# Attention products and transposes of a graph-attention kernel as 64-row tiles of the TensorE array

## The chip, the cores and the metric

The kernel runs on one core of a Trainium2 chip. The metric is the time on the device, in microseconds, of one execution; of three runs of the kernel before the median is 1093.37 us, the lowest 1090.95 and the highest 1093.93.

## What is computed

128 graphs of 64 nodes with 384 features each go through two attention layers. Each layer is followed by a residual sum or gate and a norm over the features. Everything is float32.

```python
def layer0(x, adj):                       # 6 heads of 64, dot-product attention under the graph's mask
    q, k, v = heads(x @ Wq + bq), heads(x @ Wk + bk), heads(x @ Wv + bv)
    scores = einsum('bhqd,bhkd->bhqk', q, k) / sqrt(64)
    probs = softmax(scores + where(adj, 0.0, NEG)[:, None])
    return merge(einsum('bhqk,bhkd->bhqd', probs, v)) @ Wf + bf

def layer1(x, adj):                       # 12 heads of 32, additive attention
    h = einsum('bnd,ade->bane', x, W)
    th = tanh(h)
    attn = th @ w_src + swapaxes(th @ w_dst, 2, 3)
    attn = where(attn >= 0, attn, 0.2 * attn)
    attn = softmax(where(adj[:, None], attn, -999.0))
    out = elu(merge(einsum('banm,bame->bane', attn, h) + b))
    gate = sigmoid(x @ H_w.T + H_b)
    return gate * out + (1 - gate) * x

x = layernorm(x + layer0(x, adj))
x = layernorm(x + layer1(x, adj))
```

## The kernel before

**Tiles.** The 8192 tokens are worked in 32 chunks of C = 256 tokens, that is four graphs of N = 64. A chunk is G = 2 groups of P = 128 tokens (two graphs each), and the 384 features are KT = 3 tiles of 128. Activations stand either by token (`x1`, `h`, `v`: tokens in the partitions) or by feature (`qT`, `kT`, `x1T`, `thT`, `z`, `ch`: features in the partitions), and TensorE's transposes turn one into the other.

**Order.** Each of the five engines runs a program of its own that is written out by hand, with semaphores between them. `step(T, par, on)` is one round: it works on up to five chunks at once, the chunk T - k being in its stage k (`on(k)` says if there is one). A round's work, by stage:

- stage 0: the q, k and v products (L712 to L714: each float32 product is three matmuls of split operands, high by high, high by low, low by high), the scores `qT` by `kT` (L784), and layer 0's mask and softmax on VectorE, GpSimdE and ScalarE;
- stage 1: transposes of the probabilities (L775) into bank 2 and 3, ScalarE's copies of them to `p0T` (L509), the context product `v` by `p0T` (L799), its copies to `ch` (ScalarE, L519) and the low part `cl` (VectorE, L639), the product with `wf`, the residual and the first norm;
- stage 2: `x1`'s transposes, the product with `w1` (for `h`), `h`'s copy (L526) and its transposes (L831), ScalarE's tanh to `thT` (L534), the gate's products (`hw`) with ScalarE's L545, and the logits' two halves (`w_terms` by `thT`), which ScalarE copies to `terms` (L550). SyncE writes `terms` to a scratch in DRAM and reads it back as `own_row` and, broadcast over partitions, as `nbr`;
- stage 3: layer 1's softmax over `a` = `nbr` + `own`: VectorE's L607 and GpSimdE's L404 make the sum, a half each, and leaky ReLU, mask, maximum, difference, exp, sum and division follow, spread over VectorE, GpSimdE and ScalarE; then the transposes of the probabilities (L855), their copies to `p1T` (ScalarE's L555, and for one half of the second group VectorE's L681), and the second context product `h` by `p1T` (L864);
- stage 4: elu (`el`, `u`), gating, `z` (L611), its transposes (L816), the second norm's statistics (VectorE, from L651), `rstd` and `shift` (GpSimdE, L395 to L427), and ScalarE's `res` (L539), which SyncE stores.

Six rounds are written out at the start and seven at the end, and a loop runs the 24 between, two at a time. TensorE's order in a round is: q and k products with `own_row`'s small transpose among them, `x1` transposes, v products, p0 transposes, scores, first context product, `w1`, z transposes, `wf`, h transposes, then the gate's three products with the terms and the two groups of p1 transposes among them, and the second context product.

**Zero-padded block diagonals.** A group holds two graphs, and attention doesn't cross graphs. In `p0T` and `p1T` a head's 128x128 block is zero off the two 64x64 diagonal blocks. The zeros are written once (L376, L377, two memsets on GpSimdE, counted by `s_const`), and the copies fill only the diagonal, so each copies 64 partitions:

```python
for b in range(2):
    r = slice(b * N, (b + 1) * N)
    act.activation(p0T[r, g, :, r], bank[2 + g][r, 0:J0 * P].rearrange("p (h q) -> p h q", q=N),
                   ACT.Copy).then_inc(s_t0_sb, 1)
```

A context product then contracts 128 tokens and writes 128 columns for each head. PSUM is eight banks; bank g of a pair belongs to group g.

## Time and profile before

| what | value |
|---|---|
| median of three runs | 1093.37 us |
| the runs | 1093.37, 1093.93, 1090.95 us |
| profiled execution, span | 1090.5 us |
| TensorE (PE) busy | 964.6 us, 88% |
| weight loads (PEld) busy | 882.2 us, 81% |
| VectorE (DVE) busy | 827.6 us, 76% |
| ScalarE (ACT) busy | 636.5 us, 58% |
| GpSimdE (POOL) busy | 592.9 us, 54% |
| moved by DMA | 70.47 MB |

One execution was profiled; its span is its own time from the first to the last instruction. PEld is the weight load of a matmul, which runs beside the matmul before it. A granted clock of 1.00 is TensorE at 2.4 GHz, 0.50 is 1.2 GHz.

In a timeline a line is: start in us from the span's start, busy time in us, engine, line of the kernel, operation, written tile <- read tiles (buffer numbers left out), for TensorE the part of the array (rows * columns), out <- in as partitions x elements, the number of instructions that stand together in the line, and in brackets for how many us the engine waited just before and for whom. The scores and the context products, which are not split, stand in the trace with two records for each instruction of the program. In the table of stretches PEclk is the granted clock, and the two columns behind it are the DMA engines' busy share and GB/s.

### The profile page before, as it was taken

Reading aid. Unit: us, or ns where it says so; the run is one execution under the profiler, and the core shown is the slowest. Engines: PE = TensorE matmul, PEld = TensorE weight load, DVE = VectorE, ACT = ScalarE, POOL = GpSimd, SP = SyncE. Lnnn points to the kernel's source line nnn. Section 1 sums busy time; section 2 is a strip of 40 time slices with the busy share of each in tenths; the row PEclk is TensorE's granted clock in tenths of the full one; section 3 lists DMA queues with packets and bytes.
Section 4 is the critical chain, followed back from the end, with each engine's and each line's share of the span. In section 5 each row is a group of like instructions: output and inputs, shape, how many; then the busy total and the mean of one; then the engine's idle time right before and its main releaser. Section 6 shows DMA issues by size and latency. Waiting matters only on the chain. (4 is left out here: it accounts for less than half of the span.)

```text
span 1090.5 us, 26731 instructions
## 1 busy us (share of the span) xinstructions
PE 964.6 (88%) x9574; PEld 882.2 (81%) x9574; DVE 827.6 (76%) x1325; ACT 636.5 (58%) x1320; POOL 592.9 (54%) x495
## 2 busy tenths in 40 slices
PE   5898999999999999999999999999999999995532
PEld 4898888888888888888888888889888888894522
DVE  3437877788888778888877778888877878887664
ACT  4355556566665666666656666665665666654432
POOL 2436645556665555556655556666555556654322
PEclk9999999999999999999999999999999999997775
DMA  7121222222112322221222332112222221111110
GB/s 207 55 57 35 64 62 78 78 77 75 41 52 60 76 76 76 76 57 41 69 61 76 76 76 74 40 53 71 65 76 76 76 67 36 50 32 48 46 46 29
DMA packets 62294, 70.47 MB, mean 65 GB/s; under 512 B 18096, under 2 KB 49968, under 8 KB 62256
## 3 DMA queue, kind: packets, MB, share of 16 engines
q1 hardware_dynamic: 62256, 69.96, 23.6%
q8 instruction: 24, 0.39, 0.1%
q14 instruction: 14, 0.11, 0.0%
HBM read 56.57 MB, written 13.37 MB: 64 GB/s over the span
## 5 line engine op out<-in xcount | busy, mean ns | idle before, releaser
L404 POOL TENSOR_TENSOR a<-nbr,own 128x768 f32<-128x768 f32 x32 | 68.7, 2148 | 296.5 <-DMA nbr<-terms_scratch 258.5
L412 POOL TENSOR_TENSOR a<-a,st 128x768 f32<-128x768 f32 x64 | 114.9, 1796 | 41.4 <-DVE st L623 41.4
L485 ACT ACTIVATE qT<-bank,bq_col 128x256 f32<-128x256 f32 x96 | 45.6, 475 | 123.1 <-PE bank L714 123.1
L712 PE MATMUL bank<-xh,wq_hi 128*128 128x256 f32 x288 | 87.2, 303 | 15.1 <-POOL xl L389 13.6
L586 DVE SCALAR_TENSOR_TENSOR u<-el,b_neg,bank 128x384 f32<-128x384 f32 x64 | 36.5, 612 | 84.2 <-ACT el L479 84.2
L464 ACT ACTIVATE a<-a 128x768 f32<-128x768 f32 x64 | 54.1, 845 | 76.8 <-POOL a L412 76.8
L408 POOL TENSOR_TENSOR x1l<-x1T,x1h 128x768 fp32r<-128x768 f32 x32 | 59.0, 1842 | 60.7 <-ACT x1T L497 60.7
L555 ACT ACTIVATE p1T<-bank 64x512 f32<-64x512 f32 (+1 forms) x192 | 89.0, 480 | 2.9 <-PE bank L855 0.4
L712 PE MATMUL bank<-x1h,hw_hi 128*128 128x256 f32 x288 | 88.6, 308 | 0.0
L714 PE MATMUL bank<-xh,wq_lo 128*128 128x256 f32 x288 | 80.8, 280 | 0.0
L713 PE MATMUL bank<-xl,wq_hi 128*128 128x256 f32 x288 | 80.7, 280 | 0.0
L713 PE MATMUL bank<-xl,wk_hi 128*128 128x256 f32 x288 | 80.6, 280 | 0.0
L712 PE MATMUL bank<-xh,wk_hi 128*128 128x256 f32 x288 | 80.6, 280 | 0.0
L714 PE MATMUL bank<-xh,wk_lo 128*128 128x256 f32 x288 | 80.6, 280 | 0.0
L713 PE MATMUL bank<-x1l,hw_hi 128*128 128x256 f32 x288 | 80.6, 280 | 0.0
L714 PE MATMUL bank<-x1h,hw_lo 128*128 128x256 f32 x288 | 80.5, 279 | 0.0
L712 PE MATMUL bank<-w_hi,x1h 128*128 128x384 f32 x192 | 68.7, 358 | 8.7 <-POOL x1l L408 8.7
L864 PE MATMUL bank<-p1T,h 128*32 128x128 f32 x1536 | 55.9, 281 | 23.1 <-ACT p1T L555 23.1
L620 DVE COPY_PREDICATED_SCALAR a<-no_edge,masked_val 128x768 f32 x64 | 69.7, 1089 | 6.1
L607 DVE TENSOR_TENSOR a<-nbr,own 128x768 f32<-128x768 f32 x32 | 31.7, 990 | 56.0 <-DMA nbr<-terms_scratch 48.0
L389 POOL TENSOR_TENSOR xl<-xt,xh 128x768 fp32r<-128x768 f32 x32 | 58.9, 1841 | 26.6 <-ACT xh L460 26.6
L712 PEld LDWEIGHTS bank<-xh,wq_hi 128*128 128x128 f32 x288 | 54.3, 189 | 22.7 <-issue 20.4
(128 smaller groups left out, 3404.5 us busy)
## 6 DMA issues: line engine op xcount, KB each, us to landing
nbr<-terms_scratch SPq DMA_DIRECT2D x64, 384.0 KB, 5.8
xt<-x_feat SPq DMA_DIRECT2D x32, 384.0 KB, 6.2
xtok<-x_tok SPq DMA_DIRECT2D x32, 384.0 KB, 5.5
out<-res SPq DMA_DIRECT2D x32, 384.0 KB, 2.5
adj<-adj_nodes SPq DMA_DIRECT2D x128, 16.0 KB, 5.0
terms_scratch<-terms SPq DMA_DIRECT2D x96, 8.0 KB
own_row<-terms_scratch SPq DMA_DIRECT2D x64, 6.0 KB
nbr<-wq SPq DMA_DIRECT2D x1, 576.0 KB, 4.5
```

The costliest lines, as they stand in the source:

```text
L389: pool.tensor_tensor(xl[i][:, :, :], xt[i][:, :, :], xh[i][:, :, :].bitcast(F32), ALU.subtract).then_inc(s_xl, 1)
L404: pool.tensor_tensor(a1_part(1), nbr_part(1 - par, 1), own_part(1), ALU.add).then_inc(s_add1b, 1)
L408: pool.tensor_tensor(x1l[:, :, :], x1T[par][:, :, :], x1h[:, :, :].bitcast(F32), ALU.subtract).then_inc(s_x1l, 1)
L412: pool.tensor_tensor(a1_part(part), a1_part(part), stat1(0, part), ALU.subtract).then_inc(s_sub1, 1)
L464: act.activation(a1_part(part), a1_part(part), ACT.Exp).then_inc(s_exp1, 1)
L485: act.activation(qT[:, m, :], b[:, 0:C], ACT.Identity, bias=bq_col[:, m:m + 1]).then_inc(s_qk_sb, 1)
L555: act.activation(out_ap, in_ap, ACT.Copy).then_inc((s_t1_sb, s_t1b_sb)[m], 1)
L620: dve.copy_predicated(a1[:, j, :], no_edge[:, :].unsqueeze(1).broadcast_to([P, J1 // 2, C]), masked_val[:, :].unsqueeze(2).broadcast_to([P ...
L712: pe.matmul(out_ap, lh, rh, start=(k == 0), stop=False)
L713: pe.matmul(out_ap, lh, rl, start=False, stop=False)
L714: mm = pe.matmul(out_ap, ll, rh, start=False, stop=(k == KT - 1))
L864: mm = pe.matmul(bank[2 + g][r:r + DH1, head // HEADS_PER_TILE * P:(head // HEADS_PER_TILE + 1) * P], h[prev][:, g, head * DH1:(head + 1) ...
```

## The change

**Transposes** (`flipped`, and the p0 loop that is like it). Before, a group of six (or three, twice) transposes turns 128x128 blocks with all rows of the array. After, each block of 128 rows is turned in two halves of 64 rows; the two halves are on two row tiles of the array and write 64 columns each, into two banks of a pair, one bank for each row tile. Six instructions of 128 columns become twelve of 64. A bank of a pair then holds one graph of each group where it held a group, and the operations that read it (`six`, `tokens_of`, `rows_of`) take runs of 64 elements.

**Scores.** The 24 products of 64x64 were issued group by group on two tiles (row half r into column half r). Now the two groups alternate, column half `half ^ g`, so that four products in a row lie on the four 64x64 tiles of the array; the row half decides the bank.

**Context products.** `p0T` and `p1T` hold the 64x64 blocks alone, with no zeros. A head of a group is two products, one for each graph, that contract 64 tokens and write 64 columns: 24 in place of 12 for the first layer (64 columns of the array each), 48 in place of 24 for the second (32 columns each). The row half (the graph) decides the bank.

**Copies.** `p0T` takes two full copies in place of four of 64 partitions, `p1T` four on ScalarE in place of six on ScalarE and two on VectorE. L681 goes, and the memsets L376 and L377 go.

**Waits.** Where TensorE and the readers of its banks waited for one group, they now wait for both groups, since a bank has both. `adj`, which holds the mask of layer 0, is arranged by the host for the new placing of the scores and is loaded by one DMA of 128 partitions in place of two of 64.

```diff
-        p0T = sb("p0T", [P, G, H0, P])
+        p0T = sb("p0T", [P, 2, 2, J0, N])
         st0 = [sb(f"st0_{i}", [P, 3, G, 2 * J0]) for i in range(2)]
-        ch = sb("ch", [P, G, KT, P], F32R)
-        cl = sb("cl", [P, G, KT, P], F32R)
+        ch = sb("ch", [P, KT, C], F32R)
+        cl = sb("cl", [P, KT, C], F32R)
...
-        p1T = sb("p1T", [P, G, H1, P])
+        p1T = sb("p1T", [P, G, 2, J1, N])
...
-        bank = [pb(f"bank{i}") for i in range(8)]
+        pair = [pb(f"pair{i}") for i in range(4)]
+        bank = [pair[i // 2][:, i % 2, :] for i in range(8)]
...
+        def rows_of(g):
+            return pair[3][:, :, g * KT * N:(g + 1) * KT * N].rearrange("p h (f n) -> p h f n", n=N)
+        def six(b):
+            return b[:, 0:KT * P].rearrange("p (s n) -> p s n", n=N)
+        def tokens_of(t, b):
+            return t[:, :, :].rearrange("p f (g b n) -> p (f g) b n", b=2, n=N)[:, :, b, :]
...
-                for half in range(2):
-                    sp.dma_start(adj[i][half * N:(half + 1) * N, :], adj_nodes[:, bass.ds(tok, C)]).then_inc(s_adj_in[i], 16)
+                sp.dma_start(adj[i][:, :], adj_heads[:, bass.ds(tok, C)]).then_inc(s_adj_in[i], 16)
...
-            pool.memset(p0T[:, :, :, :], 0.0).then_inc(s_const, 1)
-            pool.memset(p1T[:, :, :, :], 0.0).then_inc(s_const, 1)
...
-                        wait(act, s_t0, T, on, 1, 2, g + 1)
-                        wait(act, s_pv0, T, on, 2, 2, g + 1)
-                        for b in range(2):
-                            r = slice(b * N, (b + 1) * N)
-                            act.activation(p0T[r, g, :, r], bank[2 + g][r, 0:J0 * P].rearrange("p (h q) -> p h q", q=N),
-                                           ACT.Copy).then_inc(s_t0_sb, 1)
+                        wait(act, s_t0, T, on, 1, 1, 1)
+                        wait(act, s_pv0, T, on, 2, 1, 1)
+                        act.activation(p0T[:, g, :, :, :].rearrange("p h j n -> p (h j) n"), six(bank[2 + g]), ACT.Copy).then_inc(s_t0_sb, 1)
...
-                        act.activation(res[par][:, g, :], bank[6 + g][:, 0:D], ACT.Identity,
+                        act.activation(res[par][:, g, :].rearrange("p (f h n) -> p h f n", h=2, n=N), rows_of(g), ACT.Identity,
...
-                        wait(act, s_pv1, T, on, 4, 2, m + 1)
-                        for out_ap, in_ap in p1_blocks(m, (0, 1) if m == 0 else (0,)):
-                            act.activation(out_ap, in_ap, ACT.Copy).then_inc((s_t1_sb, s_t1b_sb)[m], 1)
+                        wait(act, s_pv1, T, on, 4, 1, 1)
+                        for half in range(2):
+                            act.activation(p1T[:, m, half, :, :], six(bank[4 + 2 * m + half]), ACT.Copy).then_inc((s_t1_sb, s_t1b_sb)[m], 1)
...
-                        dve.tensor_tensor(cl[:, g, :, :], head3(bank[6 + g]), ch[:, g, :, :].bitcast(F32), ALU.subtract).then_inc(s_cl, 1)
+                        dve.tensor_tensor(tokens_of(cl, g), six(bank[6 + g]), tokens_of(ch, g).bitcast(F32), ALU.subtract).then_inc(s_cl, 1)
...
-                    wait(dve, s_t1, T, on, 3, 2, 2)
-                    wait(dve, s_pv1, T, on, 4, 2, 2)
-                    for out_ap, in_ap in p1_blocks(1, (1,)):
-                        dve.tensor_copy(out_ap, in_ap).then_inc(s_t1b_sb, 1)
...
+            def flipped(bk, left, n):
+                for i in range(n):
+                    for half in range(2):
+                        r = slice(half * N, (half + 1) * N)
+                        mm = pe.transpose(bank[bk + half][:, i * N:(i + 1) * N], left(i)[r, :], ident[r, r])
+                return mm
...
-                    wait(pe, s_p0, T, on, 1, 1, 1)
-                    for g in range(G):
-                        wait(pe, s_x1t_sb, T, on, 2, 2, g + 1)
-                        for j in range(J0):
-                            mm = pe.transpose(bank[2 + g][:, j * P:(j + 1) * P], s0[prev][:, g, j * P:(j + 1) * P], ident[:, :])
-                        mm.then_inc(s_t0, 1)
-                if on(0):
-                    for g in range(G):
-                        for j in range(J0):
-                            for b in range(2):
+                    wait_apart(pe, *last(T, on, (s_p0, 1, 1, 1)), *last(T, on, (s_x1t_sb, 2, 2, 2)))
+                    for i in range(2 * J0):
+                        for c in range(2):
+                            r, j = slice(c * N, (c + 1) * N), i % J0
+                            mm = pe.transpose(bank[2 + c][:, i * N:(i + 1) * N], s0[prev][r, i // J0, j * P:(j + 1) * P], ident[r, r])
+                    mm.then_inc(s_t0, 1)
+                if on(0):
+                    for j in range(J0):
+                        for b in range(2):
+                            for g in range(G):
                                 t = slice(g * P + b * N, g * P + (b + 1) * N)
                                 for half in range(2):
-                                    r = slice(half * DH0, (half + 1) * DH0)
-                                    mm = pe.matmul(bank[4 + g][r, (2 * j + b) * N:(2 * j + b + 1) * N],
+                                    r, c = slice(half * DH0, (half + 1) * DH0), half ^ g
+                                    mm = pe.matmul(bank[4 + half][c * N:(c + 1) * N, (2 * j + b) * N:(2 * j + b + 1) * N],
                                                    qT[r, j, t], kT[r, j, t], start=True, stop=True)
-                        mm.then_inc(s_s0, 1)
+                    mm.then_inc(s_s0, 1)
                     if not on(1):
                         bias_product()
                 if on(1):
-                    wait(pe, s_v_sb, T, on, 1, 2, 2)
-                    for g in range(G):
-                        wait(pe, s_t0_sb, T, on, 1, 4, 2 * g + 2)
-                        if g == 0:
-                            wait_last(pe, T, on, (s_own, 3, 1, 1), (s_cl, 2, 2, 1))
-                        else:
-                            wait_last(pe, T, on, (s_t1b_sb, 4, 4, 4), (s_cl, 2, 2, 2))
-                        for head in range(H0):
-                            r, c = head % 2 * DH0, head * DH0
-                            mm = pe.matmul(bank[6 + g][r:r + DH0, head // 2 * P:(head // 2 + 1) * P],
-                                           v[prev][:, g, c:c + DH0], p0T[:, g, head, :], start=True, stop=True)
-                        mm.then_inc(s_pv0, 1)
+                    wait_apart(pe, *last(T, on, (s_v_sb, 1, 2, 2)), *last(T, on, (s_t0_sb, 1, 2, 2)),
+                               *last(T, on, (s_own, 3, 1, 1), (s_cl, 2, 2, 2)),
+                               *last(T, on, (s_t1b_sb, 4, 2, 2), (s_cl, 2, 2, 2)))
+                    for j in range(J0):
+                        for g in range(G):
+                            for b in range(2):
+                                t = slice(b * N, (b + 1) * N)
+                                for half in range(2):
+                                    head = 2 * j + half
+                                    mm = pe.matmul(bank[6 + b][half * DH0:(half + 1) * DH0, (2 * j + g) * N:(2 * j + g + 1) * N],
+                                                   v[prev][t, g, head * DH0:(head + 1) * DH0], p0T[t, half ^ g, half, j, :],
+                                                   start=True, stop=True)
+                    mm.then_inc(s_pv0, 1)
...
-                    wait(pe, s_z, T, on, 4, 1, 1)
-                    for g in range(G):
-                        wait_last(pe, T, on, (s_cl, 1, 2, g + 1), (s_own, 3, 1, 1), (s_t1b_sb, 4, 4, 4))
-                        for f in range(KT):
-                            mm = pe.transpose(bank[6 + g][:, f * P:(f + 1) * P], z[:, f, g * P:(g + 1) * P], ident[:, :])
-                        mm.then_inc(s_zt, 1)
+                    wait_apart(pe, *last(T, on, (s_z, 4, 1, 1)),
+                               *last(T, on, (s_cl, 1, 2, 2), (s_own, 3, 1, 1), (s_t1b_sb, 4, 2, 2)))
+                    flipped(6, lambda i: z[:, i % KT, i // KT * P:(i // KT + 1) * P], G * KT).then_inc(s_zt, 1)
...
+                    wait_apart(pe, *last(T, on, (s_h_sb, 2, 2, 2)), *last(T, on, (s_t0_sb, 1, 2, 2), (s_x1t_sb, 2, 2, 2)))
+                    flipped(2, lambda i: h[par][:, i % G, i // G * P:(i // G + 1) * P], KT * G).then_inc(s_ht, 1)
...
+                        flipped(4 + 2 * g, lambda j: a1[:, j, g * P:(g + 1) * P], J1).then_inc(s_t1, 1)
+                if on(3):
+                    wait_apart(pe, *last(T, on, (s_t1_sb, 3, 2, 2)), *last(T, on, (s_t1b_sb, 3, 2, 2)),
+                               *last(T, on, (s_terms_sb, 2, 1, 1), (s_u1, 4, 2, 2)))
+                    for f in range(KT):
+                        for g in range(G):
+                            for b in range(2):
+                                t = slice(b * N, (b + 1) * N)
+                                for q in range(HEADS_PER_TILE):
+                                    head = f * HEADS_PER_TILE + q
+                                    mm = pe.matmul(bank[2 + b][q * DH1:(q + 1) * DH1, (2 * f + g) * N:(2 * f + g + 1) * N],
+                                                   h[prev][t, g, head * DH1:(head + 1) * DH1],
+                                                   p1T[t, g, q % 2, head // 2, :], start=True, stop=True)
+                    mm.then_inc(s_pv1, 1)
...
```

On TensorE, from the last v product through the first context product to the first `w1` product, one round of the loop, before (`s_1` is the probabilities of layer 0, the bracket names the semaphores that the row waits for):

```order
L714 MATMUL bank<-wv_hi,xl 128x384
L775 MATMUL bank<-ident,s_1 128x128 [waits s_x1t_sb,s_p0]
L775 MATMUL bank<-ident,s_1 128x128 x2
L775 MATMUL bank<-ident,s_1 128x128 [waits s_x1t_sb]
L775 MATMUL bank<-ident,s_1 128x128 x2
L784 MATMUL bank<-kT,qT 64x64 x24
L799 MATMUL bank<-p0T,v 64x128 [waits s_own,s_t0_sb,s_v_sb]
L799 MATMUL bank<-p0T,v 64x128 x5
L799 MATMUL bank<-p0T,v 64x128 [waits s_t1b_sb,s_t0_sb]
L799 MATMUL bank<-p0T,v 64x128 x5
L712 MATMUL bank<-w_hi,x1h 128x384 [waits s_v_sb,s_x1l]
```

and after:

```order
L704 MATMUL pair<-wv_hi,xl 128x384
L770 MATMUL pair<-ident,s_1 128x64 [waits s_x1t_sb,s_p0,s_const]
L770 MATMUL pair<-ident,s_1 128x64 x11
L779 MATMUL pair<-kT,qT 64x64 x24
L794 MATMUL pair<-p0T,v 64x64 [waits s_own,s_t0_sb,s_t1b_sb,s_v_sb,s_const]
L794 MATMUL pair<-p0T,v 64x64 x23
L702 MATMUL pair<-w_hi,x1h 128x384 [waits s_v_sb,s_x1l]
```

The 42 instructions between the two products (6, 24 and 12) became 60 (12, 24 and 24), and the two waits of the context product became one, for both copies.

On TensorE, from the last `w1` product over the z transposes to the first `wf` products, before:

```order
L714 MATMUL bank<-w_hi,x1l 128x384
L816 MATMUL bank<-ident,z 128x128 [waits s_cl,s_z]
L816 MATMUL bank<-ident,z 128x128 x2
L816 MATMUL bank<-ident,z 128x128 [waits s_cl]
L816 MATMUL bank<-ident,z 128x128 x2
L712 MATMUL bank<-wf_hi,ch 128x384 [waits s_h_sb,s_cl]
L713 MATMUL bank<-wf_lo,ch 128x384
```

and after:

```order
L704 MATMUL pair<-w_hi,x1l 128x384
L718 MATMUL pair<-ident,z 128x64 [waits s_cl,s_z,s_const]
L718 MATMUL pair<-ident,z 128x64 x11
L702 MATMUL pair<-wf_hi,ch 128x384 [waits s_h_sb,s_cl]
L703 MATMUL pair<-wf_lo,ch 128x384
```

Twelve instructions stand where six stood, and `s_cl` is waited for once, with the count of both halves. At the h transposes it is the same with `s_h_sb`.

On ScalarE, from the second half of `thT` over `res` and `terms` to the `p1T` copies of the first group, before:

```order
L534 ACTIVATE thT<-bank 128x3x128 [waits s_terms,s_ht]
L243 REGISTER_ALU [waits s_shift2]
L539 ACTIVATE res<-bank,shift,rstd 128x384 [waits s_out0]
L539 ACTIVATE res<-bank,shift,rstd 128x384
L217 REGISTER_ALU
L545 ACTIVATE gate<-bank,hb_half 128x256 [waits s_gated,s_gate]
L217 REGISTER_ALU
L217 ISA [waits s_terms]
L550 ACTIVATE terms<-bank 96x256 [waits s_scratch]
L555 ACTIVATE p1T<-bank 64x8x64 [waits s_pv1,s_t1]
L555 ACTIVATE p1T<-bank 64x8x64
L555 ACTIVATE p1T<-bank 64x4x64 x2
```

and after:

```order
L529 ACTIVATE thT<-pair 128x6x64 [waits s_terms,s_ht]
L244 REGISTER_ALU [waits s_shift2]
L534 ACTIVATE res<-pair,shift,rstd 128x2x3x64 [waits s_out0]
L534 ACTIVATE res<-pair,shift,rstd 128x2x3x64
L218 REGISTER_ALU
L540 ACTIVATE gate<-pair,hb_half 128x256 [waits s_gated,s_gate]
L218 ISA [waits s_terms]
L545 ACTIVATE terms<-pair 96x256 [waits s_scratch]
L550 ACTIVATE p1T<-pair 128x384 [waits s_pv1,s_t1]
L550 ACTIVATE p1T<-pair 128x384
```

The four copies of L555 became two, L550, of 128 partitions (the two of the second group likewise two), and `thT` and `res` read in runs of 64; the order is the same.

## Rows read from the trace of the kernel before

**Rows 1.** Table of stretches: length; busy PE, PEld, DVE, ACT, POOL; clock; DMA.

```profile
240.18:928.93 688.75, 652.78 (x6570) 597.56 (x6569) 561.25 (x902) 430.46 (x902) 404.25 (x330) 1.00 0.24 66
```

**Rows 2.** Timeline of PE in one round (start, busy, engine, line, tiles).

```profile
506.86 0.82 PE L831 MATMUL bank<-ident,h 128*128 128x128 f32 x6
507.43 0.36 PE L712 MATMUL bank<-x1h,hw_hi 128*128 128x256 f32 x1
...
513.28 0.86 PE L864 MATMUL bank<-p1T,h 128*32 128x128 f32 x24 [0.41 <-ACT p1T L555]
...
513.28 0.32 PE L864 MATMUL bank<-p1T,h 128*32 128x128 f32 x4 [0.41 <-ACT p1T L555]
...
525.95 0.82 PE L775 MATMUL bank<-ident,s 128*128 128x128 f32 x6
526.70 1.61 PE L784 MATMUL bank<-kT,qT 64*64 64x64 f32 x48
528.24 1.53 PE L799 MATMUL bank<-p0T,v 128*64 128x128 f32 x24
529.71 0.44 PE L712 MATMUL bank<-w_hi,x1h 128*128 128x384 f32 x1
...
533.62 1.01 PE L816 MATMUL bank<-ident,z 128*128 128x128 f32 x6 [0.53 <-DVE cl L639]
```

**Rows 3.** Timeline of ACT, DVE and POOL, one turn from `terms` to `terms`.

```profile
510.96 0.38 ACT L550 ACTIVATE terms<-bank 96x256 f32<-96x256 f32 x1
...
522.12 0.96 DVE L607 TENSOR_TENSOR a<-nbr,own 128x768 f32<-128x768 f32 x1 [1.02 <-DMA nbr<-terms_scratch]
...
533.02 1.01 DVE L639 TENSOR_TENSOR cl<-bank,ch 128x384 fp32r<-128x384 f32 x2
...
533.95 0.94 DVE L642 TENSOR_REDUCE st<-s 128x12 f32<-128x768 f32 x1
...
538.17 0.87 ACT L534 ACTIVATE thT<-bank 128x384 f32<-128x384 f32 x2 [0.84 <-PE bank L831]
...
539.95 0.20 POOL L427 TENSOR_TENSOR shift<-zero,ve 128x2 f32<-128x2 f32 x1
...
540.26 1.24 ACT L539 ACTIVATE res<-bank,shift,rstd 128x384 f32<-128x384 f32 x2 [1.22 <-POOL shift L427]
...
541.75 0.37 ACT L550 ACTIVATE terms<-bank 96x256 f32<-96x256 f32 x1
```

**Rows 4.** Timeline of DVE and ACT, the next turn.

```profile
553.96 0.96 DVE L607 TENSOR_TENSOR a<-nbr,own 128x768 f32<-128x768 f32 x1 [1.91 <-DMA nbr<-terms_scratch]
...
573.56 0.38 ACT L550 ACTIVATE terms<-bank 96x256 f32<-96x256 f32 x1
```

**Rows 5.** Waits of DVE (idle us, how often, longest).

```profile
DVE a L607 <- DMA nbr<-terms_scratch: 48.0, 29, 4.9
```

**Rows 6.** Timeline of POOL, ACT and PE at the start.

```profile
1.21 1.38 POOL L376 MEMSET p0T<- 128x1536 f32 x1
...
2.52 2.66 POOL L377 MEMSET p1T<- 128x3072 f32 x1
...
8.54 1.16 ACT L450 ACTIVATE wk_hi<-nbr 128x1152 fp32r<-128x1152 f32 x1 [1.43 <-DMA nbr<-wk]
...
39.63 2.00 ACT L509 ACTIVATE p0T<-bank 64x384 f32<-64x384 f32 x4
...
43.70 0.42 PE L712 MATMUL bank<-wf_hi,ch 128*128 128x384 f32 x1 [0.84 <-issue]
```

**Rows 7.** Timeline of PE at the end, second context product.

```profile
1073.68 2.79 PE L864 MATMUL bank<-p1T,h 128*32 128x128 f32 x48 [0.29 <-ACT p1T L555]
```

**Rows 8.** Timeline of PE (idle before z, at `wf`), and the stretch after.

```profile
93.91 0.41 PE L712 MATMUL bank<-wf_hi,ch 128*128 128x384 f32 x1 [3.06 <-ACT h L526]
...
94.80:98.10 3.30, 3.30 (x12) 3.30 (x11) 2.49 (x5) 0.84 (x1) 2.73 (x2) 0.50 0.02 5
...
150.07 0.63 PE L775 MATMUL bank<-ident,s 128*128 128x128 f32 x4 [1.50 <-ACT x1T L497]
```

More of the change, by code:

```diff
@@ L531, in step @@
                     for g in range(G):
-                        wait(act, s_ht, T, on, 2, 2, g + 1)
+                        wait(act, s_ht, T, on, 2, 1, 1)
                         wait(act, s_terms, T, on, 3, 1, 1)
-                        act.activation(thT[:, :, g * P:(g + 1) * P], head3(bank[2 + g]), ACT.Tanh).then_inc(s_th, 1)
+                        act.activation(tokens_of(thT, g), six(bank[2 + g]), ACT.Tanh).then_inc(s_th, 1)
                 if on(4):
```

105 lines of the change are left out of this document (39 added, 66 removed).

## The prediction

> **What bounds the kernel now.** I read the table of stretches first, for how full each engine is in a steady round; then the waits, for who is late; then the timelines, from wait to wait, until they close into a ring.
>
> A round is one pass of `step`. 22 of them, from one L607 on VectorE to another, take 688.75 us, 31.31 us each [rows 1]. In a round TensorE is busy 652.78/22 = 29.67 us, VectorE 25.5, ScalarE 19.6, GpSimdE 18.4. TensorE, at 95%, looks like the bound. It isn't quite: it stands 1.64 us a round, and in each round it waits at the z transposes for VectorE's `cl` and at the second context product for ScalarE's copies [rows 2]. What it waits for is set by a ring in which TensorE does not occur [rows 3]:
>
> - ScalarE copies `terms` at 510.96; SyncE writes them to DRAM and reads them back as `own_row` and `nbr`, and `nbr` lets VectorE's L607 go at 522.12. That leg is 11.16 us.
> - From 522.12 VectorE works without a gap to L642 at 533.95; GpSimdE follows it to `shift`, 539.95 to 540.15; ScalarE's `res` waits for that (1.22 us), and after `res` and one gate comes `terms` again at 541.75. That leg is 19.63 us.
>
> The next round shows what sets the pace: the DMA leg is 553.96 - 541.75 = 12.21 us, the engines' leg 573.56 - 553.96 = 19.60 [rows 3, 4]. The engines' leg is the same within 0.03 us, the DMA leg moves, and their sum is the period. L607 waits for `nbr` 29 times of 32 [rows 5]. So the time is a start until the first `terms`, 31 turns of this ring, and an end.
>
> **The change part by part.** *What TensorE streams.* The rows of one round give pitches [rows 2]. Six 128-column transposes take 507.43 - 506.86 = 0.57 us between full-array products, about 0.10 us each, and 0.75 us (526.70 - 525.95) where the scores' tiling follows: a change of tiling costs about 0.15 us. With that taken off, the scores (48 instructions of 64 columns, two tiles side by side) take 1.54 - 0.15 = 1.4 us, 0.058 per pair; the first context product (24 of 128 columns, two tiles) 1.47 - 0.15 = 1.3, 0.11 per pair; the second (four tiles of 32) runs four at a time at the same 0.11, 24 in 0.86 us. So tiles do run together, and half the columns take half the time. If a second row tile runs beside the first in the same way:
> - transposes: six groups a round, each 6 x 0.10 becomes 6 pairs x 0.058: 0.25 us each, 1.5 in sum;
> - scores: 24 pairs become 12 fours: 0.7;
> - first context product: 12 pairs of 128 become 12 fours of 64: 0.6; second: 12 fours of 128 become 12 eights of 64: 0.6.
>
> That is 3.4 us less. Against it stand changes of tiling. Before, a round has nine (own_row two, scores one, context one, back one, terms two, second context two); after, each transpose group between full-array products adds two (x, z, h, the second p1), p0 and the first p1 one each, and scores to context falls away: 18. Nine more at 0.15 are 1.35 us. **TensorE's round gets some 2.1 us shorter**, to about 27.6.
>
> Neither end of that is shown for 64-row tiles. The upper bound of the time is that instructions can't be issued faster than in the densest stretch (scores: 48 products in 1.54 us, 32 ns each): the second context product's 96 would take 3.1 us, 1.8 more than now, the first 0.2 more, the scores would gain nothing, and with the nine changes less the transposes' 1.5 TensorE would lose about 1.9 us a round; I take the gain, since four products start inside 0.02 us [rows 2].
>
> The Trainium skill speaks against it: "TensorE: Matmul & The Clock Gate", Part 1, says that start to start never drops below about 25 ns however few the columns. The trace agrees on the mean (24 in 0.86 us, less the last one's own length, is 25 ns) and not within a group of four. By that rule a round's 72 + 48 + 48 + 96 = 264 short instructions take 6.6 us (an estimate) in place of 7.6 or so now, and the nine changes eat it: TensorE's round would stay as it is, and the first rival below would lose its ground. "TensorEngine Tiling (Array Packing)", Tiling Modes, has the drain at each change of mode; the 0.15 us is this trace's price of it.
>
> *What that is worth.* In the steady rounds nothing: the ring has no TensorE in it, and TensorE meets the same `cl`, `x1T` and `p1T` and stands longer there. Nothing in the ring's legs is removed: VectorE's L681 (its share of p1T's copies, gone) comes after the legs' last VectorE instruction and before a wait; SyncE's one `adj` load in place of two is issued behind `nbr`; `res`, `cl` and the norm's statistics keep their element counts. Their access breaks into runs of 64; ScalarE's L509 already writes such runs, 64x384, at 2.00/4 = 0.50 us, against 0.87/2 = 0.44 for whole 128x384 copies, with starting costs in both [rows 3, 6], so I price this between 0 and +0.1 us a round and take 0. ScalarE's `p0T` and `p1T` copies shrink from ten to six a round, four fewer at about 0.5 us, outside the legs too.
>
> *Merged waits.* z's transposes now wait for both halves of `cl`, the second about 0.5 us after the first (two in 1.01 us [rows 3]), and `h`'s copy to `thT` waits for all twelve. With two changes of tiling more, `thT` comes about 0.4 to 0.5 us later; it ended at 539.04 and `res` started at 540.26 [rows 3]. That cover holds; without it the 0.5 us would be paid in each of 31 rounds, 15 us.
>
> *Start and end.* Ahead of the first `terms` TensorE and ScalarE do lie on the path. In the second round `wf` at 43.70 waits behind ScalarE's four `p0T` copies (39.63 to 41.63) and `ch` [rows 6]: two copies in place of four free it 1.0 us earlier. In the third round TensorE itself is late: p0 transposes, scores and context are 0.25 + 0.7 + 0.6 = 1.55 shorter, of which ScalarE's copies let through about 1.1. The two GpSimdE memsets that go (2.66 and 1.38 us) lie beside the load of `wk`, for which ScalarE waits 1.43 us more at 8.54 [rows 6]: 0, at most 0.6 with the shorter SyncE queue; I take 0.3. At the end the second context product at 1.2 GHz takes 2.79 us [rows 7] and halves, but now waits for all copies: 0.3. **Sum: -1.0 - 1.1 - 0.3 - 0.3 = -2.7 us.** The profiled execution's span is 1090.5; that makes 1087.8. The runs shown are 1090.95 to 1093.93 with median 1093.37, so the same difference gives **1090.7 us**.
>
> **The rivals.**
>
> *A colder TensorE (slower).* What TensorE saves it stands idle, in a lump. Its p0 transposes stay tied to `x1T`; from there to the z transposes it gets 0.25 + 0.7 + 0.6 shorter, less some 0.35 for the merged waits, 1.2 us, and z waits for the second half of `cl`: 0.53 + 1.2 + 0.5, an idle of 2.2 us in each round. An idle of 1.50 us left the granted clock at 2.4 GHz; one of 3.06 us was followed by 3.3 us at 0.50, that is 1.2 GHz [rows 8]. 2.2 lies between. A fall there stretches `wf` and the h transposes by about 1.7 us; `thT`'s cover is 1.2 less 0.5, so `res` and the ring are 1.0 us later for each fall. It decides as soon as a third of the rounds fall: ten falls give 1101, every round 1119.
>
> *TensorE's time is the time (faster).* Then 2.1 x 31 = 65 us go: 1026. For it speaks 95% busy; against it the engines' leg, fixed at 19.6 while TensorE's waits vary.
>
> *The row tiles don't overlap, or issue is the limit.* TensorE's round grows by up to 1.9, its idle of 1.64 is used up and `thT`'s cover with it: 0 to +0.5 us a round, 1091 to 1106.
>
> *The ring's own legs grow* by the broken-up copies: 0.1 x 31, 1094.
>
> **How the numbers follow.** Forecast (ring unchanged, start and end shorter): 0.52, with a range of its own from 1086 to 1095. Colder TensorE 0.25, no overlap or issue 0.07, legs 0.08, TensorE-bound 0.08. About 0.3%, 3.3 us, can be told from no change, that is 1090.1 to 1096.7. Of the forecast 0.22 lies under that and 0.30 in it; the colder clock with few falls, and half of the last two slow rivals, bring "same" to 0.43; the faster rival makes "faster" 0.30; the rest, 0.27, is slower. The range runs from 1085 to 1104: it leaves out the TensorE-bound case and the clock falling in nearly every round.
>
> **What would show it.** Right: L607 to `terms` still 19.6 us, the DMA leg 11 to 12.5, TensorE busy near 27.6 us a round, with a longer idle before the z transposes and at p0, granted clock 1.00; pairs, fours and eights 0.06 us apart; first `terms` about 2.4 us earlier. Wrong: the engines' leg away from 19.6 (longer with 0.50 stretches: the clock; longer without: the copies), or `res` waiting for `thT` in place of `shift`. A DMA leg that differs on the mean by 0.1 us moves the time by 3 us, as much as all that I count; that is what most easily makes the sign wrong.

## The result

The changed kernel takes 1152.1 us (median, 1149.78 to 1155.28), the kernel before 1092.98 us in the same runs (1090.95 to 1093.93): ratio 1.0546, interval 1.0525 to 1.0568. It is 59 us slower. The prediction said 1090.7 us, with a range that ended at 1104.

The page of the changed kernel's profile, its lines for the engines, for TensorE's clock and for the loads of instructions (queue, packets, MB, share):

```profile
span 1153.4 us, 33199 instructions
...
PE 934.3 (81%) x13030; PEld 847.8 (74%) x13030; DVE 818.2 (71%) x1261; ACT 573.5 (50%) x1192; POOL 587.4 (51%) x493
...
PEclk9998999989899999989999998998999889997775
...
q8 instruction: 131, 2.15, 0.9%
```

The same two lines of the kernel before:

```profile
PEclk9999999999999999999999999999999999997775
...
q8 instruction: 24, 0.39, 0.1%
```

TensorE is busy for 30 us less, as meant. But it stands more, its granted clock is below 0.9 in eight slices ahead of the end, where the kernel before has none, and the queue that loads instructions moves 131 packets of 16 KB in place of 24. By the times of these packets, none was loaded in the kernel before between 230 and 931 us, which is the loop; in the changed kernel they come all through the loop, nine for each pass of two rounds.

The waits (engine, line, releaser: us in all, times, longest) of the changed kernel, three that have grown and one to compare with [rows 5]:

```profile
POOL a L402 <- DVE own L592: 141.0, 11, 13.6
...
DVE own L592 <- PE pair L749: 84.8, 28, 7.6
...
PE pair L702 <- issue: 56.9, 12, 5.2
...
DVE a L602 <- DMA nbr<-terms_scratch: 52.0, 18, 5.8
```

In the kernel before `own` waits so:

```profile
DVE own L597 <- PE bank L751: 23.3, 29, 2.2
```

"issue" is a time in which nothing that the profile shows held the engine. Eleven of the twelve are the loop's jumps back, one in every second round. GpSimdE's half of the sum (`a`) waits for `own` eleven times. The timeline around one of the jumps, with PE, DVE and ACT:

```profile
503.39 0.38 ACT L545 ACTIVATE terms<-pair 96x256 f32<-96x256 f32 x1
...
505.88 1.16 PE L852 MATMUL pair<-p1T,h 64*32 64x64 f32 x96 [0.29 <-ACT p1T L550]
...
512.04 0.58 PE L702 MATMUL pair<-xh,wq_hi 128*128 128x256 f32 x1 [4.99 <-issue]
...
518.07 0.40 PE L749 MATMUL pair<-ident,own_row 24*128 24x24 f32 x2
...
518.50 0.18 DVE L592 COPY own<-pair 128x24 f32<-128x24 f32 x1 [6.80 <-PE pair L749]
518.62 0.96 DVE L596 SCALAR_TENSOR_TENSOR u<-gate,u 128x768 f32<-128x768 f32 x1
519.49 2.23 DVE L602 TENSOR_TENSOR a<-nbr,own 128x768 f32<-128x768 f32 x1
...
539.10 0.37 ACT L545 ACTIVATE terms<-pair 96x256 f32<-96x256 f32 x1
```

The last instruction of the loop's body is the second context product at 505.88; the first of the next pass is the q product at 512.04, 4.99 us after TensorE ran dry. What follows it runs slowly, too: the granted clock fell while TensorE stood, at 508.79, and the table of stretches has TensorE at 0.50, that is 1.2 GHz, until 515.62. In each of the eleven stands the clock falls in this way.

```profile
508.79:515.62 6.83, 3.58 (x17) 3.59 (x18) 2.36 (x4) 0.32 (x1) 0.00 (x0) 0.50 0.71 169
```

So `own_row`'s small transpose, which stands among the q and k products, ends at 518.47, and `own` at 518.68, 15.29 us after `terms` began. In the kernel before the rows are:

```profile
519.60 0.40 PE L751 MATMUL bank<-ident,own_row 24*128 24x24 f32 x2
520.03 0.18 DVE L597 COPY own<-bank 128x24 f32<-128x24 f32 x1 [0.69 <-PE bank L751]
520.14 0.96 DVE L601 SCALAR_TENSOR_TENSOR u<-gate,u 128x768 f32<-128x768 f32 x1
```

There `own` is ready at 520.21, 9.25 us after its `terms`. VectorE's program then has `u`, 0.96 us long, ahead of the sum L607, for which it waits another 1.02 us for `nbr` [rows 3]. The sum needs `nbr` and `own`, so that `own` has a cover of 1.02 us. The jump makes `own` 6.0 us later: 4.3 us by the first q product, and 1.7 more from there to `own_row`'s transpose, at the lower clock. The cover is used up, `u` and the sum follow `own` without a gap, and the leg from `terms` to the sum becomes 16.1 us here, 4.9 more than the 11.16 of [rows 3].

Over the whole run, from the rows of `terms` and of the sum (32 each): in the 11 rounds with a jump this leg is 15.7 to 16.95 us, mean 16.35, against 11.78 in the kernel before, the mean over its loop. That is 11 x 4.57 = 50 us. The rest of these legs comes to 8.7 us more in sum, the engines' legs from the sum to `terms` to 6.6 (five of them are 20.3 to 20.7 us long, most others 19.6), and start and end are 2.7 us shorter. Together 63 us, the difference of the two spans.

### The profile page after: what moved, and what is told of

It reads as the page before. It is cut to its first block and busy times, and to the rows that moved or that the text cites. A ratio compares the mean times of both kernels' runs of the same rounds, so it can differ in the third digit from the quotient of the medians.

```text
span 1153.4 us, 33199 instructions
## 1 busy us (share of the span) xinstructions
PE 934.3 (81%) x13030; PEld 847.8 (74%) x13030; DVE 818.2 (71%) x1261; ACT 573.5 (50%) x1192; POOL 587.4 (51%) x493
## 5 line engine op out<-in xcount | busy, mean ns | idle before, releaser
L702 PE MATMUL pair<-xh,wq_hi 128*128 128x256 f32 x288 | 93.0, 323 | 70.1 <-issue 55.2
L676 DVE TENSOR_SCALAR x<-y,mv,rstd 128x384 f32<-128x384 f32 x64 | 74.2, 1199 | 28.1 <-POOL rstd L395 28.1
L702 PE MATMUL pair<-x1h,hw_hi 128*128 128x256 f32 x288 | 90.0, 312 | 0.0
L703 PE MATMUL pair<-xl,wq_hi 128*128 128x256 f32 x288 | 85.8, 298 | 1.3 <-issue 0.6
L704 PE MATMUL pair<-xh,wq_lo 128*128 128x256 f32 x288 | 85.6, 297 | 0.0
L702 PE MATMUL pair<-xh,wk_hi 128*128 128x256 f32 x288 | 84.5, 293 | 0.0
L703 PE MATMUL pair<-xl,wk_hi 128*128 128x256 f32 x288 | 84.1, 292 | 0.0
L704 PE MATMUL pair<-xh,wk_lo 128*128 128x256 f32 x288 | 83.5, 290 | 0.0
L703 PE MATMUL pair<-x1l,hw_hi 128*128 128x256 f32 x288 | 80.3, 279 | 0.0
L704 PE MATMUL pair<-x1h,hw_lo 128*128 128x256 f32 x288 | 79.9, 277 | 0.0
```

The costliest lines, as they stand in the source:

```text
L676: dve.tensor_scalar(x1[:, g, :], y[:, g, :], mv[0][:, g, 0:1], rstd[0][:, g:g + 1], ALU.subtract, ALU.mult).then_inc(s_x1, 1)
L702: pe.matmul(out_ap, lh, rh, start=(k == 0), stop=False)
L703: pe.matmul(out_ap, lh, rl, start=False, stop=False)
L704: mm = pe.matmul(out_ap, ll, rh, start=False, stop=(k == KT - 1))
```

## The experiments

The runs are numbered in the order in which they were made, and stand here by question.

**Is it the jump, and what about it?** The theory at this point: TensorE's instructions for one pass of the loop no longer stay loaded, and each jump back waits for them. One pass is 1258 TensorE instructions before (matmuls, weight loads and what controls them, counted between two of the trace's loop branches) and 1687 after. The rival: the shorter TensorE work stands idle, its clock falls, and the stand at the loop's top is part of that. Four runs.

```diff
-            with eng.Fori(0, rounds) as i:
+            with nc.Fori(0, rounds, engines=[eng.engine], hint_back_edge=True) as i:
```

First run:

> The changed kernel with one edit: each engine is told at the top of every pass of the loop that its closing branch will be taken. Loop theory (in the changed kernel TensorE's instructions for one pass of the loop no longer stay loaded; each of the 11 taken jumps back leaves it standing about 5 us at the first q product, and that makes 11 rounds 36.0 us long where the others take 32): with the target asked for ahead, the 5 us stands go, 11 x 4.5 = 50 us, and the time is 1095 to 1108; the rest over the kernel before is the clock's falls. Clock theory (the shorter TensorE work stands idle, the granted clock falls to 0.50 in most rounds, and the stand at the loop's start is the same loss seen elsewhere): 1145 to 1155, with falls as before.

1101.9 us (1.0086, 1.0068 to 1.0104). The stands are down to 0.4 us, and the loads in the loop are gone:

```profile
q8 instruction: 32, 0.52, 0.2%
```

```diff
-            with eng.Fori(0, rounds) as i:
-                for half in range(2):
-                    step(i * 2 + (first + half), half, lambda k: True)
+            with eng.Fori(0, rounds // 2) as i:
+                for r in range(4):
+                    step(i * 4 + (first + r), r % 2, lambda k: True)
```

Second run:

> The changed kernel with four rounds in the loop's body in place of two, 6 passes in place of 12, so 5 jumps back in place of 11. Loop theory: the stand at each jump stays near 5 us and six of them go, 6 x 4.5 = 27 us: 1120 to 1130. Clock theory: nothing in a round changes, 1145 to 1155. If a longer body made each jump cost more (more of it to be loaded again) the time would be above 1130.

1120.75 us (1.0267, 1.0228 to 1.0306), in the loop theory's range. Five stands of 3.5 to 4.5 us are left, at the five jumps.

```diff
-            with eng.Fori(0, rounds) as i:
-                for half in range(2):
-                    step(i * 2 + (first + half), half, lambda k: True)
+            for t in range(first, first + 2 * rounds):
+                step(t, t % 2, lambda k: True)
```

Third run:

> The changed kernel with no loop: all rounds written out. Loop theory: no jump, no stand of 5 us; 1095 to 1108, as with the hint. Clock theory: 1145 to 1155. If loading straight code were the limit, TensorE would show stands of some us spread over the rounds, and the time would be above 1130.

1105.84 us (1.0115, 1.0099 to 1.0132), in the loop theory's range. TensorE has no stand of this kind in it.

The same edit in the kernel before:

Fourth run:

> The kernel before with no loop, as the control of the third run: its loop's jumps show no stand of TensorE over 0.2 us, so all theories expect 1090 to 1096, within 0.3% of the kernel before. A difference here would be what written-out code costs or gives by itself, and is to be taken off the third run.

1096.08 us (1.0029, 1.0006 to 1.0052): 3 us, at the edge of what can be told. Written-out code is loaded all the way (77 packets on the queue), but TensorE doesn't stand for it. In the profiled execution the leg from `terms` to the sum is 12.40 us on the mean in place of 11.78, but that execution is the longest of the ten (1100.46 us), so it isn't shown that the loading costs this. The trace has 19,791 TensorE instructions here and 26,672 in the third run, with 77 and 104 packets: a packet holds about 256.

The hint in the kernel before is the control of the first run:

Twelfth run:

> The kernel before with the hint at the loop's top, as the control of the first run. Its loop stays loaded and its jumps show no stand: 1090 to 1096, no difference. A gain of some us would mean that the hint gives something by itself, and that the first run overstates what the jumps cost in the changed kernel.

1095.45 us against 1095.16 (1.001, 0.9998 to 1.0021): the hint gives nothing by itself. So the jumps are worth 1152.1 - 1101.9 = 50 us of the 59, and the clock alone, as the rival had it, is not the cause: its falls in the stands went with the stands.

**The count of instructions, or the 64-row tiles?** Two runs turn the two apart: full-array products with many instructions, and row tiles with fewer.

```diff
-                        for head in range(H0):
...
+                        for j in range(J0):
+                            for b in range(2):
+                                for head in (2 * j, 2 * j + 1):
+                                    r, c, o = head % 2 * DH0, head * DH0, j * P + b * N
+                                    mm = pe.matmul(bank[6 + g][r:r + DH0, o:o + N],
+                                                   v[prev][:, g, c:c + DH0], p0T[:, g, head, b * N:(b + 1) * N], start=True, stop=True)
...
+                    if in_loop[0]:
+                        for w in range(4):
+                            pe.wait_ge(s_wload[w], 16)
+                        pe.wait_ge(s_const, CONSTS)
```

(The second context product is split in the same way.)

Fifth run:

> The kernel before, with no row tile and no other bank, but more TensorE instructions in the loop: each product of the two context steps is split in two of 64 columns (same columns in sum, 144 more instructions with their weight loads a round), and one satisfied wait group (two instructions) stands ahead of each third split product in the loop (90 a round). A pass of the loop has 1727 TensorE instructions in place of 1258 (the changed kernel has 1687). Loop theory: TensorE stands near 5 us at each of the 11 jumps back and the time is 1135 to 1155. If the stands came from the 64-row tiles or their banks: no stand, 1090 to 1100. What the added waits cost by themselves would show evenly in all rounds, not at the jumps.

1142.22 us (1.0447, 1.0421 to 1.0473). The kernel before, with no row tile and no other bank but more instructions, loses 50 us, as much as the changed kernel at its jumps. Its waits show the stands at the loop's first product:

```profile
PE bank L714 <- issue: 40.7, 12, 3.9
```

and its page the loads:

```profile
q8 instruction: 129, 2.11, 0.7%
```

The 11 legs with a jump are 15.4 to 16.5 us (one 17.24), the others of the loop 11.2 to 12.7, so that the added waits cost nothing in them, and the engines' legs are 19.63 as ever.

```diff
-                    for f in range(KT):
+                    for f in range(1):
                         for g in range(G):
                             for b in range(2):
```

Sixth run:

> The changed kernel with its plain loop, and only the first third of the second context product's instructions (heads 0 to 3 of 12 are computed, the rest left out): every kind of 64-row tile is still there, but a pass of the loop has 1431 TensorE instructions in place of 1687. Loop theory: if 1431 still stay loaded, no stand at the jumps and 1093 to 1105, as with the hint; if the bound is lower than that, stands as before and 1140 to 1152. If the stands came from the tiles: 1140 to 1152 in any case.

1099.05 us (1.0051, 1.0033 to 1.0069). Every kind of row tile runs, the pass is shorter, and no jump has a stand over 0.3 us. From its waits, and from its page:

```profile
PE pair L702 <- issue: 3.8, 9, 1.7
```

```profile
q8 instruction: 27, 0.44, 0.2%
```

So it is the count: in a plain loop 1431 instructions stayed loaded, 1687 and 1727 did not. It isn't the room alone. With the hint 1688 stayed, and in the seventh and the thirteenth run below, which have the hint, 1760 and 1808 did: 33 and 34 packets in the whole run, none in the loop. Why a plain loop of 1687 is loaded again in every pass, no run shows.

**What the hint leaves: 9 us.** In the first run's profile one round without a fall of the clock and one with it. The stretches are from sum to sum, and the fall:

```profile
461.57:492.88 31.31, 27.28 (x407) 24.60 (x405) 25.36 (x40) 17.20 (x38) 18.40 (x15) 1.00 0.24 68
...
442.51:445.92 3.41, 3.41 (x13) 3.41 (x12) 3.15 (x9) 0.85 (x1) 3.33 (x4) 0.50 0.00 0
```

The timeline ahead of that fall and after it:

```profile
441.28 0.58 PE L718 MATMUL pair<-ident,z 64*128 64x64 f32 x12 [1.96 <-DVE cl L634]
...
446.93 0.20 POOL L425 TENSOR_TENSOR shift<-zero,ve 128x2 f32<-128x2 f32 x1
...
447.40 0.88 ACT L529 ACTIVATE thT<-pair 128x384 f32<-128x384 f32 x2 [2.98 <-PE pair L718]
448.16 1.24 ACT L534 ACTIVATE res<-pair,shift,rstd 128x384 f32<-128x384 f32 x2
449.63 0.39 ACT L545 ACTIVATE terms<-pair 96x256 f32<-96x256 f32 x1
```

TensorE stands 1.96 us for `cl`, the granted clock falls to 1.2 GHz 1.2 us after it starts again, `thT` waits 2.98 us, and `res` comes right behind `thT`: `shift` had been there since 447.13. That engines' leg is 20.43 us in place of 19.65. Idles of 1.95 us stand before z in nearly every round; the fall follows in some of them, and the rows don't tell which. Seven engines' legs of the run are 20.34 to 20.43.

```diff
+                if on(2) and on(4):
+                    for r in range(2):
+                        for k in range(KT):
+                            (lh, ll), (rh, rl) = tokens(x1h, x1l, slice(0, P))(k), weight("w1", slice(0, P))(k)
+                            for left, right in ((lh, rh), (lh, rl), (ll, rh)):
+                                pe.matmul(bank[2][:, 384:512], left, right, start=True, stop=True)
                 if on(4):
                     wait_apart(pe, *last(T, on, (s_z, 4, 1, 1)),
```

Seventh run:

> The kernel of the first run (hint) with 18 products of 128x128 by 128x128 put ahead of the z transposes in each full round, results unused, in a bank that is free there: some 1.0 us of work in an idle of 1.95 us. Clock theory of the rest (1101.9 against 1092.8): 7 or 8 rounds in which the clock falls after that idle each cost the engines' leg 0.75 us and some more around; with the idle under 1.1 us the falls go, all engines' legs are 19.6, and the time is 1092 to 1097. If the rest has another cause (the copies in runs of 64, the DMA leg): 1100 to 1104. If the added work itself delays z: over 1104.

1098.1 us (1.005, 1.0036 to 1.0065), between the two cases. Six falls were left in the loop and one just behind its end, the six at another place: behind idles before the p0 transposes. One such idle in the timeline, and the table of stretches behind it:

```profile
524.19 0.59 PE L770 MATMUL pair<-ident,s 64*128 64x64 f32 x12 [1.38 <-ACT x1T L495]
```

```profile
525.90:529.32 3.42, 3.42 (x54) 3.30 (x55) 3.29 (x5) 0.91 (x2) 2.29 (x3) 0.50 0.00 0
```

That decided nothing, so both idles were filled:

```diff
+                if on(1) and on(2) and on(4):
+                    hi, lo = W["w1"]
+                    for r in range(2):
+                        for k in range(KT):
+                            for left in (hi, lo):
+                                pe.matmul(bank[7][:, 384:512], left[:, k, 0:P], hi[:, k, 0:P], start=True, stop=True)
                 if on(1):
                     wait_apart(pe, *last(T, on, (s_p0, 1, 1, 1)), *last(T, on, (s_x1t_sb, 2, 2, 2)))
```

Thirteenth run:

> As the seventh run (hint, 18 products of filler ahead of the z transposes), with 12 more full-array products of 128 columns on constant data ahead of the p0 transposes, where the seventh run's seven falls of the clock came after idles of 1.35 to 1.98 us. Clock theory: with both idles near 1 us or less no fall is left in the loop, every engines' leg is 19.65, and the time is 1091 to 1096. If the 5.6 us left over the kernel before in the seventh run have another cause than the falls: 1096 to 1099 with no falls. If the fillers delay the transposes behind them: over 1099, with longer engines' legs in all rounds.

1094.3 us (1.0017, 1.0006 to 1.0027), in the clock theory's range, no fall between 96 and 987 us, and the engines' legs are 19.63 to 19.66 in the loop (one 19.78). TensorE then does work that nobody needs and is busier than before [rows 1]:

```profile
240.18:928.93 688.75, 673.81 (x9604) 624.35 (x9603) 554.65 (x857) 387.07 (x814) 403.32 (x330) 1.00 0.24 65
```

So some 7.5 of the 9 us went with the falls, and what the change saves on TensorE comes out at no gain: 1094.3 against 1092.4.

**Was the ring right, and does the change pay where TensorE bounds?** The ring says that the second norm's tail (`shift`, `res`, one gate) sets the pace, with no TensorE in it. It can be taken out of the ring by order alone, on ScalarE and on SyncE:

```diff
                 if on(2):
                     for g in range(G):
...
+                if on(2):
+                    gate_m(0)
+                    wait(act, s_terms, T, on, 2, 1, 1)
+                    wait(act, s_scratch, T, on, 3, 16 * KT, 16 * KT)
+                    act.activation(terms[0:96, :], bank[3][0:96, 0:C], ACT.Copy).then_inc(s_terms_sb, 1)
                 if on(4):
                     wait(act, s_shift2, T, on, 4, 1, 1)
...
+                if on(2):
+                    exchange(T, par, on, 2)
                 if on(4):
                     i, tok = par, offset(T, 4)
...
-                if on(2):
-                    exchange(T, par, on, 2)
```

Eighth run:

> The kernel before, with ScalarE's first gate and terms copy put ahead of res, and SyncE's exchange ahead of the store of res: the ring then leaves out the second norm (GpSimdE's shift and res). Ring theory: terms is ready behind thT (539.04 in the trace of before) and gate 0, near 540.2 in place of 541.75, the engines' leg is 18.0 to 18.3, and the period goes towards TensorE's own 29.7 to 30.3 us: 31 x 1.0 to 1.5 us less, 1046 to 1063. If TensorE set the period already, or the ring closes some other way: 1085 to 1095.

1041.66 us (0.9534, 0.9509 to 0.9559), better than all that was forecast: 51 us less. The engines' leg is 18.22 us on the mean, the DMA leg 11.48, and TensorE is busy for 98.8% of the loop, by the table of stretches:

```profile
240.18:880.00 639.82, 632.35 (x6444) 588.96 (x6443) 544.47 (x890) 429.34 (x884) 400.40 (x328) 1.00 0.24 68
```

The timeline of ScalarE:

```profile
547.22 0.87 ACT L534 ACTIVATE thT<-bank 128x384 f32<-128x384 f32 x2 [1.21 <-PE bank L835]
548.47 0.47 ACT L539 ACTIVATE gate<-bank,hb_half 128x256 f32<-128x256 f32 x1 [0.37 <-PE bank L718]
549.13 0.38 ACT L545 ACTIVATE terms<-bank 96x256 f32<-96x256 f32 x1 [0.19 <-PE bank L848]
549.41 1.22 ACT L550 ACTIVATE res<-bank,shift,rstd 128x384 f32<-128x384 f32 x2
```

`terms` now waits for TensorE and no longer for `shift`. Here a shorter TensorE should tell. The same order in the changed kernel with the hint:

Ninth run:

> The changed kernel with the hint, and with the order of the eighth run (first gate and terms ahead of res, exchange ahead of the store). In the eighth run TensorE was idle 0.36 us a round of 29.7, so there TensorE is at its limit and the ring close to it. If the ring still sets the pace (DMA leg 11.5, VectorE to cl 12.0, then z, wf, h, thT and terms some 6 us): 29.3 to 29.7 us a round, 1030 to 1045, and the saved TensorE time shows as idle again, with falls of the clock. If TensorE alone set the eighth run's pace: its 28.1 us a round, 31 x 1.5 less, 990 to 1005.

1066.67 us (0.9747, 0.9715 to 0.9779): outside both ranges, and 25 us slower than the full-array form in the same order (23 by the ratios, since the kernel before took 1095.16 us beside this run and 1092.5 beside the eighth). In a round without a fall the engines' leg is 18.47 us, no shorter than 18.22; with a fall it is 20.0 (once 20.4), ten times. The timeline around a fall, and the stretch of the fall itself:

```profile
335.50 0.59 PE L722 MATMUL pair<-ident,z 64*128 64x64 f32 x12 [1.95 <-DVE cl L638]
...
341.55 0.87 ACT L529 ACTIVATE thT<-pair 128x384 f32<-128x384 f32 x2 [2.90 <-PE pair L722]
342.77 0.47 ACT L534 ACTIVATE gate<-pair,hb_half 128x256 f32<-128x256 f32 x1 [0.35 <-PE pair L708]
343.44 0.38 ACT L540 ACTIVATE terms<-pair 96x256 f32<-96x256 f32 x1 [0.19 <-PE pair L837]
```

```profile
336.13:339.55 3.42, 3.42 (x11) 3.42 (x12) 2.68 (x9) 0.84 (x1) 3.18 (x4) 0.50 0.00 0
```

With the norm out of the ring, `cl`, z, wf, h and `thT` are in it, and `thT` has no cover any more: a fall is paid in full, 1.5 us. The transposes in that part gain nothing: from the first z transpose to the first h transpose it is 309.16 - 305.27 = 3.89 us in this run, and 546.55 - 542.73 = 3.82 in the full-array form.

Two more put the h transposes ahead of z and wf on TensorE, so that `thT` would wait for neither, in the changed kernel and in the one before:

Tenth run:

> As the ninth, with the h transposes put ahead of the z transposes and of wf on TensorE, so that thT and terms no longer wait for cl and wf. The ring's engines' leg is then VectorE's sum to ScalarE's h copy (12.6 us in the eighth run), h transposes, thT and terms (about 2.6): near 15.5, with the DMA leg 27 us, below TensorE's 28.1 a round. If TensorE is then the bound, 28.1 to 28.8 us a round and 995 to 1015. If h comes later because TensorE waits longer for it, or the clock falls in most rounds: 1015 to 1040.

1075.72 us (0.9815, 0.9786 to 0.9844), over both ranges.

Eleventh run:

> The eighth run's kernel (before, terms first) with the h transposes ahead of z as in the tenth. TensorE was idle 0.36 us a round there, so shortening the ring can give no more than 31 x 0.36 = 11 us, and waiting for h costs up to 1 us a round: 1030 to 1065. Beside the tenth it shows what the 64-row tiles are worth where TensorE is the bound: 25 to 45 us if they save 1 to 1.5 us a round.

1056.79 us (0.9651, 0.9631 to 0.9671), in the range for itself, but the 25 to 45 us that the tiles were to be worth beside it came out as 19 lost. Both are slower than without that move. TensorE waits for ScalarE's copy of `h`, and z, wf and the first gate's product stand behind: in the tenth run ScalarE's first gate, which is ahead of `terms`, waits 89 us in all for TensorE's product. That copy is ready 12.4 us after VectorE's sum, `cl` 11.9, and so nothing was taken out of the ring. In this pair, too, the full-array form is faster, by 19 us.

The best of all is the eighth run, 1041.66 us, with nothing of the change in it.

## Why the prediction was wrong

**The step that failed** is the list of what could delay the ring. "the ring has no TensorE in it" overlooked `own`: the sum needs `own` as well as `nbr`, and `own` comes through a small transpose on TensorE with 1.0 us of cover. So the leg that the prediction took for the DMA's alone, 11 to 12.5 us, was 16.35 where `own` came late. The prediction asked for the cover of `thT` ahead of `res`, not for this one. What used it up was not in the working at all: TensorE's instructions grew from 1258 to 1687 for a pass of the loop. The prediction counted the added ones, and costed each instruction's time on the array but not what it takes to hold them. That was 50 of the 59 us; most of the other 9 is the colder TensorE below, which had a chance of its own. The profile of before has the place to ask: its page has the queue's 24 packets, and none of them falls in the loop.

**The rival of the colder TensorE** was right in mechanism, and its sizes were close. Idle before z: 2.2 us forecast, 1.95 measured. The cost of a fall: 1.0 forecast, 0.75 measured. With the hint the time was 1101.9, where "ten falls give 1101" was written; that these agree so well is partly luck, since the first run has seven long engines' legs of 0.75 us more, 5 us in sum. It had 0.25 of the chances and should have had more: it was priced on idles of 1.50 and 3.06 us alone, and the kernel before stands 1.6 us a round in sum without a fall in its loop, while in the seventh run 1.38 us was followed by one.

**TensorE's time** was right: 27.28 us busy in a round at full clock, against 27.6 forecast. Pairs, fours and eights run together as taken: the scores' 48 take 0.93 us in the trace, the second context product's 96 take 1.16. The upper bound of 32 ns an instruction did not hold, and the rule of the Trainium skill ("TensorE: Matmul & The Clock Gate", Part 1) that start to start never drops below about 25 ns does not hold across tiles, to which the prediction applied it: 96 in 1.16 us is 12 ns on the mean. That rival is out.

**The engines' leg** kept its 19.6 us (19.61 to 19.66 without a fall, against 19.61 to 19.63 before), so the copies in runs of 64 cost next to nothing, as taken, and the merged waits stayed under `thT`'s cover.

**Start and end:** -1.6 us to the first `terms` (forecast -2.4) and -1.0 after the last (forecast -0.3): -2.7 in sum. That this is the forecast's sum is luck, as the parts missed by 0.8 and 0.7 in opposite directions; in the first run it was -1.0.

**TensorE-bound** was rightly left out: taking the second norm out of the ring gave 51 us with TensorE's work unchanged.

The Trainium skill has the mechanism that was missed: "Runtime: NRT & Kernel Launch", Instruction fetch mechanics, says that instructions are loaded in blocks of 16 KB and that a branch whose target isn't held stalls. The traces agree on the blocks and on the stall (3.3 to 5.2 us). On how much is held the section has two figures, two blocks and, for TensorE, 2048 instructions. By the first the loop of 1258 would have stalled, by the second the one of 1687 would not, and the traces agree with neither: in a plain loop 1431 instructions of a pass, more than five blocks, were held for 690 us with no load, and 1687 were loaded again in each pass.

## What to carry to other kernels

Count the instructions of a loop's body for each engine, not only their time: smaller tiles buy array time with instructions, and a plain loop's body that is too long to stay loaded (here over 1431 TensorE instructions and at most 1687) costs some us on that engine at every jump back. The load packets on the page, and "issue" waits at the loop's first instruction, tell it; a hint on the loop's branch gave 50 us here. And an engine that is off the critical path gained nothing here from shorter work. It stands longer, and TensorE's clock may fall for that; look for what closes the ring first, as here, where two copies and the exchange behind them, moved ahead, gave 51 us.

## What was not expected of the hardware

- 1431 TensorE instructions in a plain loop's body stayed loaded, 1687 and 1727 did not; with a hint at the top of the body 1688, 1760 and 1808 did (32 to 34 loads in the whole run against 131).
- Without the hint a body of 1687 instructions, 6.6 blocks of 16 KB at 256 instructions each, loaded nine blocks for each pass, more than it is long.
- The granted clock fell within the stand of 5 us at the jump (0.50 from 508.79 to 515.62). Of the 6.0 us that `own` came later, 4.3 are the stand's and 1.7 the clock's.
- An idle of 1.38 us was followed by a fall in one round, idles of 1.95 us by none in most. What decides it beside the length stays open here.
